# Where the value products of a two-image attention block stand in TensorE's order

## The diff under test

The table of slots at which TensorE multiplies each item's probabilities with the values is changed for phases 0 to 3; the entries of phases 4 and 5 and all other tables stay.

```diff
 VALUE_SLOTS = [
-    [113, 146, 178, 210, 241, 243, 245, 246],
-    [337, 353, 369, 385, 418, 450, 482, 500],
-    [545, 577, 609, 611],
-    [657, 706, 738, 740],
+    [130, 130, 194, 194, 242, 242, 246, 246],
+    [345, 345, 377, 377, 434, 434, 500, 500],
+    [561, 561, 611, 611],
+    [690, 690, 740, 740],
     [801, 817, 849, 850],
     [929, 945, 961, 980],
 ]
```

More of the change, by code:

```diff
@@ L142 @@
 VALUE_SLOTS = [
-    [113, 146, 178, 210, 241, 243, 245, 246],
-    [337, 353, 369, 385, 418, 450, 482, 500],
-    [545, 577, 609, 611],
-    [657, 706, 738, 740],
-    [801, 817, 849, 850],
+    [130, 130, 194, 194, 242, 242, 246, 246],
+    [345, 345, 377, 377, 434, 434, 500, 500],
+    [561, 561, 611, 611],
+    [690, 690, 740, 740],
+    [817, 817, 849, 850],
     [929, 945, 961, 980],
```

## What the kernel has to compute

```python
# L0: x is (16, 32, 32, 64), tokens are the 1024 pixels
h = group_norm(x, gn_scale, gn_bias, groups=16)
q, k, v = nin(h, wq, bq), nin(h, wk, bk), nin(h, wv, bv)
w = softmax(einsum("qc,kc->qk", q, k) * 64 ** -0.5)          # 1024 x 1024
x = x + nin(einsum("qk,kc->qc", w, v), wo, bo)
# L1
t = x.reshape(16, 1024, 64)
n = layer_norm(t); q, k, v = n @ Wq.T, n @ Wk.T, n @ Wv.T
t = t + softmax(where(causal, q @ k.T / sqrt(64), -inf)) @ v
# experts choose tokens: softmax over the 1024 tokens, top 8 of each of 32 experts
n = layer_norm(t); probs = softmax(n @ gate_w.T + gate_b, axis=tokens)
topv, topi = top_k(probs, 8)
out = gelu([sum_k topv * n[topi], 1] @ weight1); out = [out, 1] @ weight2
t = t + scatter_add(topi, topv * out)
```

## Where the time went without the edit

| | |
|---|---|
| timed, median of 3 | 159.15 us |
| profiled execution, its time | 159.12 us |
| its span, slowest core (core 2); all cores | 157.3 us; 153.1 to 157.3 |
| granted TensorE clock, core 2; all cores | 0.913; 0.913 to 0.963 |
| busy: PE, VectorE, ScalarE, GpSimd | 138.9, 99.8, 68.1, 52.7 us |
| chain that ended last: PE, VectorE, ScalarE | 66%, 15%, 10% of the span |
| PE busy from 36.0 to 54.7 us (phase 0) | 18.50 of 18.70 us |
| PE busy from 54.7 to 80.0 us (phase 1) | 24.28 of 25.30 us |
| PE busy from 80.0 to 93.0, 93.0 to 107.0 us (phases 2 and 3) | 12.00 of 13.00, 12.52 of 14.00 us |
| value products: the x_sb group (phases 0, 1); the normed group | 64 records, 17.0 us; 60 records, 12.0 us |

### Profiler output for the unedited kernel

The page is one execution under the profiler, slowest core; times in us unless marked ns, Lnnn a source line. Parts: engine busy times, 40 slices in busy tenths (PEclk is TensorE's granted clock), DMA queues, the critical chain, the costliest instruction groups (busy, mean ns, idle before and its releaser), DMA issues.

```text
span 157.3 us, 2778 instructions; the slowest of 8 cores (153.1 to 157.3 us)
## 1 busy us (share of the span) xinstructions
PE 138.9 (88%) x995; PEld 83.8 (53%) x995; DVE 99.8 (63%) x286; ACT 68.1 (43%) x134; POOL 52.7 (33%) x54
## 2 busy tenths in 40 slices
PE   7579969789999999999998879999999778889891
PEld 7557537445453362344373436744664354488691
DVE  0666696999997449845689835789537563086011
ACT  2736226544444154496335593354464223244200
POOL 6052910051664702566920500823522318000000
PEclk9965556999999999999999999999999955799999
DMA  4899981000000000000000000000000000000004
GB/s 89 218 286 292 317 271 48 0 0 0 0 0 4 0 2 0 0 0 4 0 0 0 2 0 4 2 0 4 0 0 0 4 0 2 0 0 0 4 6 133
DMA packets 3344, 6.66 MB, mean 42 GB/s; under 512 B 762, under 2 KB 2554, under 8 KB 3074
## 3 DMA queue, kind: packets, MB, share of 16 engines
q1 hardware_dynamic: 2178, 5.77, 11.8%
q10 hardware_dynamic: 1152, 0.71, 2.0%
HBM read 5.95 MB, written 0.52 MB: 41 GB/s over the span
## 4 chain that ended last, share of the span: by engine, by line
PE 66%; DVE 15%; ACT 10%; issue 3%; DMA 3%; POOL 1%; ACTq 0%; DVEq 0%; POOLq 0%
PE values_out L849 15%; PE scores L828 8%; PE maxima_in L802 7%; DVE maxima L1406 6%; PE scores L830 6%; ACT probs L1088 4%; PE proj_ps L758 4%; PE maxima_in L774 3%; DMA xt<-in_x_t 3%; PE fin_ps L736 3%; PE values_out L856 2%; PE fin_ps L766 2%; PE fin_ps L781 2%; PE proj_ps L977 1%; PE scores L960 1%
## 5 line engine op out<-in xcount | busy, mean ns | idle before, releaser
L1088 ACT ACTIVATE probs<-scores 128x512 f32<-128x512 f32 (+3 forms) x62 | 31.1, 517 | 31.9 <-PE scores L830 29.1
L1406 DVE TENSOR_REDUCE maxima<-maxima_in 128x1 f32<-128x512 f32 (+3 forms) x62 | 34.2, 580 | 9.4 <-PE maxima_in L802 8.8
L565 POOL TENSOR_TENSOR prob_sum<-prob_sum,probs 128x1024 f32<-128x1024 f32 (+2 forms) x11 | 22.3, 2024 | 19.0 <-ACT probs L1088 9.8
L828 PE MATMUL scores<-queries_lo,keys_hi 72*128 72x512 f32 (+3 forms) x62 | 26.1, 421 | 1.9 <-ACT probs L1088 1.3
L802 PE MATMUL maxima_in<-keys,queries 128*128 128x512 f32 (+3 forms) x62 | 24.5, 437 | 1.6 <-DVE maxima L1406 1.5
L830 PE MATMUL scores<-queries,keys 128*128 128x512 f32 (+3 forms) x62 | 22.5, 364 | 0.0
L828 PEld LDWEIGHTS scores<-queries_lo,keys_hi 72*128 72x128 f32 x62 | 12.0, 193 | 14.0 <-ACT probs L1088 10.1
L849 PE MATMUL values_out<-probs,x_sb 128*64 128x512 f32 x64 | 17.0, 616 | 0.5 <-ACT probs L1088 0.3
L802 PEld LDWEIGHTS maxima_in<-keys,queries 128*128 128x128 f32 x62 | 12.4, 212 | 8.7 <-issue 6.7
L1167 POOL TENSOR_TENSOR ln_rstd<-ln_var,minus_half 128x4 f32<-128x4 f32 (+1 forms) x6 | 8.6, 1430 | 25.0 <-DVE ln_var L1361 17.9
L849 PE MATMUL values_out<-probs,normed 128*64 128x512 f32 (+3 forms) x60 | 12.0, 453 | 0.5 <-ACT probs L1088 0.3
(11 more groups left out here) (202 smaller groups left out, 214.2 us busy)
## 6 DMA issues: line engine op xcount, KB each, us to landing
w_sb<-in_w SPq DMA_DIRECT2D x2, 2048.0 KB, 16.4
xt<-in_x_t SPq DMA_DIRECT2D x2, 256.0 KB, 4.8
x_sb<-in_x SPq DMA_DIRECT2D x2, 256.0 KB, 7.0
out<-t_all SPq DMA_DIRECT2D x5, 64.0 KB, 1.7
out<-t_all ACTq DMA_DIRECT2D x3, 64.0 KB, 1.8
channel_consts<-in_by_channel ACTq DMA_DIRECT2D x1, 176.5 KB, 6.9
masks_f<-in_shape_masks ACTq DMA_DIRECT2D x2, 64.0 KB, 6.5
masks_f<-in_shape_masks ACTq DMA_DIRECT2D x1, 128.0 KB, 7.9
```

Source lines behind the costliest of these rows:

```text
L565: ins = ops.tensor_tensor(view(total[:, :]), view(base[:, :]), view(new), ALU.add)
L828: pe.matmul(bank, keys_hi[s][n][:, key_cols(t)], queries_lo[s][n][:, columns], start=not masked, stop=False, skip_group_check=masked)
L1088: nc.scalar.activation(probs[:, i % NP, lo:hi], scores[:, (PHASE_START[d] // GRAIN + u) % NST, 0:hi - lo], ACT.Exp, scale=SCALE).then_inc( ...
L1406: V.reduce_max(maxima[s][:, c, h:h + 1], maxima_in[:, p % NM, 0:w * P], AX.X).then_inc(maxima_taken, 1)
```

## Forecast, written ahead of the run

TensorE was taken to bound phases 0 and 1. Joins saving 1.0, 0.4, 0.5 and 0.2 us against moves losing 1.9 and 0.9 gave +0.7 us, some absorbed later: 159.7 us predicted, range 158.4 to 160.8.

## Measured

The kernel now needs 2.9% more time.

The changed kernel takes 164.29 us (median of 4 runs, 162.82 to 165.26) against 159.13 us (4 runs) for the kernel before: 1.0286 times as long, 95% interval 1.015 to 1.0422.

A forecast was written before the change was run, and what follows sets the result against it.

The forecast's parts named there:

- the sum: Whole kernel: -1.0 - 0.4 - 0.5 - 0.2 + 1.9 + 0.9 = +0.7 us, with some absorbed later.
- three joins were to save 1.0 us: Phase 0: three more joined value products, each saving about 0.34 us, together 1.0 us.
- Each join did save what was said: Two joined items take 1.94 us against 2.09 for two lone ones; with fewer transitions, about 0.34 us saved per join.
- ScalarE waits while TensorE has work: Phase 0: exponentials of slots 128 and 192 wait for values, but TensorE has a second item to do meanwhile.
- the first two joins were to save 0.7 us and expose 0.3: Phase 1: first two joins save 0.7 us and expose about 0.3 us of waiting for exponentials; -0.4 us in the sum.
- The 1.9 us to be lost by moving items 4 and 5: Phase 1: item 5 waits for its late exponential, delaying scores, queries and first causal piece; 1.9 us lost.
- The last join: Phase 1: its last joined pair saves about 0.5 us.
- Phase 2, -0.2 us: Phase 2: joining saves about 0.2 us.
- Phase 3, +0.9 us: Phase 3: item 0 moves behind the 0.93 us wait for ScalarE, which grows; some 0.9 us lost net of the join.
- some would be absorbed later: Whole kernel: part of the summed +0.7 us is absorbed later; no size given for that part.

## Looking back

### Why the prediction was wrong

The direction was right (slower). The size, +0.7 us forecast and +5.2 us measured, and the range up to 160.8 us were not.

**The main cause of the slowdown** is the order of the work around the two places where ScalarE copies the causal keys. The change takes value products that TensorE could do during these copies and lays them behind (phase 3), or lets one that isn't ready bar the work that is (phase 1). TensorE then stood 1.63 and 0.83 us in phase 1, and 2.03 and 1.06 us in phase 3. With five value products (items 4 and 5 of phase 1, items 0 to 2 of phase 3) at their old slots and all other joins kept, the kernel took 158.85 us, the same as before (158.83 beside it): against the changed kernel phase 1 fell from 28.68 to 26.66 us and phase 3 from 18.44 to 15.42 us.

**Two steps failed most, by about as much each. The first: the sum had no term for TensorE's clock.** Each stand was priced at its own length. Yet TensorE was at the full level of 2.4 GHz before them, and behind them it fell to 1.2 GHz: on six of eight cores in phase 3, where it had been busy for about half of the 4 us before (1.98 of 4.00), and on one core in phase 1. The half clock cost 1.6 us in phase 3 and 2.4 us in phase 1. With unused matmuls laid into the two long stands, and the order otherwise the same, the clock stayed at 1.00 from 36 to 124 us on all eight cores and phase 3 took 16.85 us; the time was 162.49 us (1.0236 of the kernel before, against 1.0286 without them, with overlapping intervals). So of the 5.2 us some 3.4 to 3.7 are the order alone, and 1.5 to 1.8 are left for the clock. That the clock fell at the stands is shown; its share of the time is not clear of the noise. The slowest core of the profiled execution, core 0, carried the fall in phase 1. The Trainium skill, page "TensorE: Matmul & The Clock Gate", section "HAM oscillation — how this bites in real kernels", tells of a kernel in which waits between matmul bursts, longer ones than here, throttled TensorE again, so that each next burst started cold. The trace agrees in kind, and here stands of about 2 us were enough: the joined pair behind the stand took 3.01 us with it empty and 1.73 us with it filled.

**The second: phase 0, where three joins were to save 1.0 us. Wrong in sign.** It took 0.6 us more. Each join did save what was said (a pair takes 1.94 us), and the forecast rightly saw that ScalarE waits while TensorE has work. It left out VectorE, which lives on the pieces that TensorE puts between the value products: behind a joined pair of 1.87 us it ran dry for 1.10 us, then its backlog held all three banks and TensorE waited 1.15 us. With the first pair alone taken apart again, phase 0 fell from 30.42 to 29.48 us; the 0.3 us below the 29.76 of before are less than the 0.7 us that its two other joins should save, and what took the rest stays open. By itself the longer phase 0 did not show in the time: with nothing else changed the ratio to the kernel before was 0.9993 (0.9951 to 1.0035). In the kernel before, VectorE was busy for 15.01 of the 18.70 us from 36.0 to 54.7 us, and I didn't read that as a warning.

**Phase 1, where the first two joins were to save 0.7 us and expose 0.3: mis-sized.** From its start to the transposes the phase grew by 0.15 us, where -0.4 was forecast: two new waits for exponentials, 0.3 and 0.5 us by the distance of the starts around them, took what the joins gave. **The 1.9 us to be lost by moving items 4 and 5: right.** From the transposes to the first causal piece it was 4.72 us before (67.41 to 72.13) and 6.73 us after (65.20 to 71.93), 2.0 us more. The last join saved 0.3 us where 0.5 was forecast.

**Phase 2, -0.2 us: right** (-0.28). **Phase 3, +0.9 us: mechanism right, size off.** Without the clock it was +1.43. The wait grew from 0.93 to 2.03 us as forecast; missed was that the item at slot 706 had also covered the time until VectorE had read the queries out of `fin_ps`, so the row sums behind them waited 1.06 us instead of 0.2.

**Phase 4, -0.24 us**, has no term, because I had overlooked in the diff that its first two value products are joined as well.

**That some would be absorbed later: not so.** Up to phase 5 nothing came back, and the stretch behind it did not get shorter by more than it varies between cores (42.2 to 44.5 us).

The order alone thus costs 3.4 us where the sum had 0.7: 1.6 of the difference come from phase 0, 0.8 from phase 1, 0.5 from phase 3, less 0.3 from phases 2 and 4. The direction did not hang on the two steps that failed most: with phase 0 as forecast and no fall of the clock the sum of the stretches would still be about +1.7 us.

### What to carry to other kernels

- Before value products or other ready work are bunched on an engine that takes its work in order, look for the places where that engine will wait for another, and ask what fills them now. Here 0.34 us saved per join stood against 2.0 us lost at one such place and 1.4 us, net of the joins, at the other.
- A new stand of about 2 us on a TensorE that was always busy may cost more than its length: look whether the clock can fall behind it, and add what the next stretch costs at half of it (here 1.6 and 2.4 us).
- An engine fed in between (here VectorE, with row-maximum pieces) needs its next input within what its queue of banks holds. A longer burst of other work on the feeding engine comes back as a wait of its own.

### What the runs showed of the hardware

- Joining two float32 value products of 512 columns into one run of matmuls brings the second to 0.86 us (1.94 against 1.08 us for the rows), and saves the slower step in and out of them. Phase 4, where the first value product moved to join the second and nothing else changed, is 0.24 us shorter.
- Whether the clock falls differs between the cores of one execution. With the same stands of 2.03 and 1.63 us core 6 of the changed kernel kept its full clock, six cores lost it in phase 3 and one in phase 1, while stands of at most 0.93 us in the kernel before brought no fall between 36 and 120 us on any core.
- All cores of all kernels here pass through the low clock near the end, between about 120 and 145 us, for a time that differs from core to core. The last stretch took 42.0 to 46.7 us with the same instructions, by how long the core stays at the low clock in it: about 42.2 us with some 3 us of it, 43.2 with 7, 44.4 with 10 and 46.6 with 17. Meanwhile the phases before it agree within about 0.2 us between cores of one kernel wherever the clock is full, apart from phase 0, which begins in a low stretch. As the time is that of the slowest core, a gain or loss of 0.6 to 0.9 us in a phase did not show clearly in it.
- Removing a fall in phase 3 did not shorten the cores by its 1.6 us: from the first scores to the end the median core took 135.63 us with the fillers and 135.89 us without. What stays open is why the later low stretch was longer then.
